# The GNN's two weight matrices applied to x before the aggregation instead of after it

## What was changed

The table holds (x - mean) W12 / deviation instead of the normalised x. During the sort TensorE transposes every bin's x (`x_turned`), takes the means from the transposed tiles by matmuls with a constant column (`x_means`), folds the centring into W12 (`centre`), and multiplies every bin with it (`project`); ScalarE copies the transposes to SBUF, scales the products into `acc` and splits them for the table. `rows`, `rows_T`, `linear` and `linear_add` go; in the experts' stage VectorE adds the bias to x (`x_and_bias`) and then the bin's accumulator (`rows_add`). `x_turned`, `x_means` and the combination of the weights now stand ahead of the sort's first step on TensorE. Six instead of 12 pieces of the experts' weights are split during the sort and the other pieces between the first gathered entries; 13 instead of 15 pairs of entries come before the first expert.

```diff
-            load_weights(range(W_FIRST + 4))
+            load_weights(range(4))
...
-            load_weights(range(W_FIRST + 4, NW))
+            load_weights(range(4, W_EARLY))
...
+            load_weights(range(W_EARLY, NW))
...
+            def x_transposed(n):
+                act.wait_ge(s["xT_done"], n + 1)
+                r = len(twos(n)) * P
+                nc.scalar.activation(xT(n), PT[:, n % 2, :].rearrange("p (k r) -> p k r", k=KD)[:, :, 0:r],
+                                     ACT.Copy).then_inc(s["xT_sb"], 1)
...
+            def projected(n):
+                act.wait_ge(s["proj_done"], n + 1)
+                for i, t in enumerate(twos(n)):
+                    nc.scalar.activation(acc[:, t, :], product(n)[:, i, :], ACT.Copy,
+                                         scale=xrs[:, t:t + 1]).then_inc(s["acc_set"], 1)
+                if n >= 4:
+                    act.wait_ge(s[f"nst_stored{n % 4}"], 16 * (n // 4))
+                act.wait_ge(s["acc_set"], twos(n)[-1] + 1)
+                w = len(twos(n))
+                nc.scalar.activation(nsx[:, 2 * (n % 4):2 * (n % 4) + w, 0:D], acc[:, 2 * n:2 * n + w, :],
+                                     ACT.Copy).then_inc(s["xnhi_ready"], 1)
+            def projected_low(n):
+                act.wait_ge(s["xnd_done"], n + 1)
+                w = len(twos(n))
+                nc.scalar.activation(nsx[:, 2 * (n % 4):2 * (n % 4) + w, D:2 * D], PN[:, 0:w, :],
+                                     ACT.Copy).then_inc(s["xnlo_ready"], 1)
...
+            for n in range(TWOS):
+                x_transposed(n)
+                count(n % 2 * COUNTS[1])
+            act.wait_ge(s["x_summed"], 1)
+            nc.scalar.activation(nmean[:], PL[:, 0, 0:BINS], ACT.Copy).then_inc(s["nmean_ready"], 1)
             act.wait_ge(s["prep_pe"], 1)
...
-            def rows(g):
...
-                for i in range(GS[g]):
-                    nc.scalar.activation(hs[:, i, :], accf[:, bass.ds(b[i] * D, D)], ACT.Copy).then_inc(s["hs_ready"], 1)
...
-                nc.scalar.activation(hT[:, :, 2 * half * P:2 * half * P + w], PQk[:, :, 0:w], ACT.Copy).then_inc(s["hT_sb"], 1)
...
-            def linear_add(g, half):
+            def x_and_bias(g, half):
                 n, par = len(bins_of(g, half)), g % 2
                 if half == 0:
                     dve.wait_ge(s[f"xt_in{par}"], loads_upto(g))
-                dve.wait_ge(s["lin_done"], halves_upto(g, half))
-                to = xt[:, par, 2 * half:2 * half + n, :].rearrange("p t d -> p (t d)")
-                V.tensor_tensor(to, to, PQ[:, 0:n * D], ALU.add).then_inc(s["x2_ready"], 1)
+                to = xt[:, par, 2 * half:2 * half + n, :]
+                V.tensor_tensor(to, to, b12[:].unsqueeze(1).broadcast_to([P, n, D]), ALU.add).then_inc(s["xb_ready"], 1)
+            def rows_add(g, half):
+                first, n = FIRST[g] + 2 * half, len(bins_of(g, half))
+                _, b = nc.values_load_multi_w_load_instructions(
+                    ordi[0:1, first:first + n], engines=[ENG.DVE], min_val=0, max_val=BINS - 1,
+                    skip_runtime_bounds_check_because=IN_RANGE)
+                dve.wait_ge(s["acc_done"], min(2 * pairs_upto(first + n), NENT))
+                dve.wait_ge(s["xb_ready"], halves_upto(g, half))
+                for i in range(n):
+                    to = xt[:, g % 2, 2 * half + i, :]
+                    ins = V.tensor_tensor(to, to, accf[:, bass.ds(b[i] * D, D)], ALU.add)
+                ins.then_inc(s["x2_ready"], 1)
...
+            def x_turned(n):
+                if n >= 2:
+                    pe.wait_ge(s["xT_sb"], n - 1)
+                for i, t in enumerate(twos(n)):
+                    for k in range(KD):
+                        last = T_.transpose(PT[:, n % 2, k * D + i * P:k * D + i * P + P], acc[:, t, k * P:(k + 1) * P],
+                                            ident[:])
+                last.then_inc(s["xT_done"], 1)
+            def x_means(n):
+                pe.wait_ge(s["xT_sb"], n + 1)
+                for i, t in enumerate(twos(n)):
+                    for k in range(KD):
+                        last = T_.matmul(PL[:, 0, t:t + 1], xT(n)[:, k, i * P:(i + 1) * P], negd[:, 0:1], start=k == 0,
+                                         stop=k == KD - 1)
+                if n == TWOS - 1:
+                    last.then_inc(s["x_summed"], 1)
...
+            def centre():
+                pe.wait_ge(s["prep_act"], KH + 2)
+                for m in range(KD):
+                    for k in range(KD):
+                        last = T_.matmul(PN[:, m, :], (cmat if k == m else negd)[:], W12[:, k, :], start=k == 0,
+                                         stop=k == KD - 1)
+                last.then_inc(s["prep_pe"], 1)
...
+            def project(n):
+                if n >= 2:
+                    pe.wait_ge(s["acc_set"], twos(n - 2)[-1] + 1)
+                for i in range(len(twos(n))):
+                    for k in range(KD):
+                        last = T_.matmul(product(n)[:, i, :], xT(n)[:, k, i * P:(i + 1) * P], W12[:, k, :], start=k == 0,
+                                         stop=k == KD - 1)
+                last.then_inc(s["proj_done"], 1)
             def rows_rest(pairs):
                 for n in pairs:
+                    if n + 1 < TWOS:
+                        project(n + 1)
                     pe.wait_ge(s["xnhi_ready"], n + 1)
-                    if n >= 2:
-                        pe.wait_ge(s["xnlo_ready"], n - 1)
+                    if n:
+                        pe.wait_ge(s["xnlo_ready"], n)
                     w = len(twos(n))
-                    T_.matmul(rest(n)[:, 0:w, :], ident[:], acc[:, 2 * n:2 * n + w, :], start=True, stop=False)
-                    T_.matmul(rest(n)[:, 0:w, :], nid[:], nsx[:, 2 * (n % 4):2 * (n % 4) + w, 0:D], start=False,
+                    T_.matmul(PN[:, 0:w, :], ident[:], acc[:, 2 * n:2 * n + w, :], start=True, stop=False)
+                    T_.matmul(PN[:, 0:w, :], nid[:], nsx[:, 2 * (n % 4):2 * (n % 4) + w, 0:D], start=False,
                               stop=True).then_inc(s["xnd_done"], 1)
...
+            pe.wait_ge(s["consts"], 22)
+            pe.wait_ge(s["x_in"], 16 * 5)
+            x_turned(0)
+            for n in range(TWOS):
+                if n + 1 < TWOS:
+                    x_turned(n + 1)
+                x_means(n)
+            pe.wait_ge(s["xT_sb"], TWOS)
+            prep()
             pe.wait_ge(s["diag"], 18)
...
+                if j == 1:
+                    centre()
...
-            def rows_T(g, half):
-                pe.wait_ge(s["hs_ready"], FIRST[g] + bins_of(g, half)[-1] + 1)
-                if half:
-                    pe.wait_ge(s["hT_sb"], halves_upto(g, 0))
-                elif g:
-                    pe.wait_ge(s["bo_added"], halves_upto(g, -1))
-                for i in bins_of(g, half):
-                    for k in range(KD):
-                        last = T_.transpose(PQk[:, k, i % 2 * P:(i % 2 + 1) * P], hs[:, i, k * P:(k + 1) * P], ident[:])
-                last.then_inc(s["hT_done"], 1)
-            def linear(g, half):
-                pe.wait_ge(s["hT_sb"], halves_upto(g + 1, -1))
-                if half:
-                    pe.wait_ge(s["x2_ready"], halves_upto(g, 0))
-                for i in bins_of(g, half):
-                    for k in range(KD):
-                        T_.matmul(PQ[:, (i % 2) * D:(i % 2) * D + D], hT[:, k, i * P:(i + 1) * P],
-                                  W12[:, k, :], start=k == 0, stop=False)
-                    last = T_.matmul(PQ[:, (i % 2) * D:(i % 2) * D + D], ones3[:], b3[:],
-                                     start=False, stop=True)
-                last.then_inc(s["lin_done"], 1)
...
-PRO_PAIRS = 15
-DUE = 3
-PRO_AT = {"rows_T": 9, "linear": 10, "shift": 11, "y_T": 12, "y_low": 13}
+PRO_PAIRS = 13
+DUE = 5
+BIAS_AT = 3
+XRS_AT = 8
+COUNTS = (28, 1, 1)
...
-W_FIRST = 12
+W_FIRST = 6
+W_EARLY = 16
...
-W_AT, w_all = shares([(1, "B", 6), (2, "A", 3), (2, "B", 3)])
-XN_AT, xn_all = shares([(4, "B", 4), (5, "A", 3), (5, "B", 5), (6, "A", 2), (6, "B", 6), (7, "A", 4), (7, "B", 1)])
+W_AT, w_all = shares([(7, "A", 5), (7, "B", 1)])
+XN_AT, xn_all = shares([(2, "B", 3), (3, "A", 1), (3, "B", 4), (4, "A", 1), (4, "B", 4), (5, "A", 2), (5, "B", 3),
+                        (6, "A", 1), (6, "S", 3), (6, "B", 3)])
...
```

More of the change, by code:

```diff
@@ L16 @@
+import itertools
 from contextlib import ExitStack
@@ L66, in need, with pairs_upto @@
     return BOUND * bins // BINS
+def pairs_upto(bins):
+    return -(-need(bins) // 2)
 def pairs_for(g):
-    return -(-need(FIRST[g + 1]) // 2)
+    return pairs_upto(FIRST[g + 1])
 def entry_plan():
@@ L89, in entry_plan @@
     plan = [[[next(order) for _ in place] for place in step] for step in plan]
+    for g in range(1, G):
+        if nhalf(g) == 2:
+            x = EX * (g - 1) + DUE - 1
```

(121 more changed lines are left out.)

199 lines of the change are left out of this document (62 added, 137 removed).

## The computation

```python
# x: 6250 x 256, 100000 edges (src, dst), dst skewed
def gnn(x, edge_row, edge_col, W1, b1, W2, b2):        # W1 256x512, W2 512x256
    agg = segment_sum(x[edge_col], edge_row, num_segments=6250)
    return ((agg + x) @ W1 + b1) @ W2 + b2
...
x = x + gnn(layernorm(x), src, dst, W1, b1, W2, b2)
x = x + ffn(layernorm(x))      # 8 experts: 256->256->256->256, batch norm + relu, softmax router, weighted sum
```

## The kernel as it stood

| | |
|---|---|
| time, median of 3 | 1627.49 us (1624.64 to 1631.41) |
| the profiled execution | 1633.35 us, span 1630.0 us |
| TensorE busy (matmul / weight load) | 1284.2 us (79%) / 829.4 us (51%) |
| VectorE / ScalarE / GpSimd busy | 1182.9 (73%) / 912.2 (56%) / 804.8 us (49%) |
| mean granted TensorE clock | 0.933 of full speed |

### One profiled run, no edit

How to read it: one execution, slowest core, us unless ns; L and a number is a source line. 1 busy time by engine, 2 the same in 40 slices (tenths; PEclk the granted TensorE clock), 3 DMA queues, 4 the chain that set the end, 5 groups by cost and what they waited for, 6 DMA issues and landing times. The chain is left out here.

```text
span 1630.0 us, 26379 instructions
## 1 busy us (share of the span) xinstructions
PE 1284.2 (79%) x8370; PEld 829.4 (51%) x8370; DVE 1182.9 (73%) x3421; ACT 912.2 (56%) x1737; POOL 804.8 (49%) x869
## 2 busy tenths in 40 slices
PE   0175874356877878899889988889888889899996
PEld 0144452245655545555555555555555555566665
DVE  9988987346667666777777777777777777787665
ACT  8959662235454444546545465554555546566777
POOL 1100007566656666666666666666666666654000
PEclk9987986587899899899999999999999999999999
DMA  9320224233233333333333324233333433323000
GB/s 291 98 78 1 78 82 148 83 89 103 85 99 90 90 113 90 109 91 88 114 89 114 90 86 115 85 114 88 92 112 91 115 87 91 114 79 91 1 17 14
DMA packets 82236, 150.87 MB, mean 93 GB/s; under 512 B 16855, under 2 KB 55034, under 8 KB 82100
## 3 DMA queue, kind: packets, MB, share of 16 engines
q0 software_dynamic: 39840, 108.84, 23.5%
q1 hardware_dynamic: 42260, 40.36, 7.8%
HBM read 129.87 MB, written 19.27 MB: 91 GB/s over the span
## 5 line engine op out<-in xcount | busy, mean ns | idle before, releaser
L490 POOL DMA_INDIRECT gbuf<-xn_hilo,dsti x830 | 787.2, 948 | 551.2 <-issue 201.6
L1430 PE MATMUL PA<-yT,wsplit 128*128 128x512 f16 (+3 forms) x1440 | 316.5, 362 | 14.1 <-DVE h L1093 10.3
L670 ACT ACTIVATE h<-PB,bnt,bns 128x512 f16<-128x512 f32 (+3 forms) x240 | 167.9, 699 | 284.2 <-remote 151.2
L1446 PE MATMUL PB<-h,wsplit 128*128 128x512 f16 (+3 forms) x1440 | 297.4, 343 | 8.7 <-issue 8.6
L659 ACT ACTIVATE h<-PA,bnt,bns 128x512 f16<-128x512 f32 (+3 forms) x240 | 167.3, 697 | 231.4 <-PE PA L1430 114.2
L1430 PEld LDWEIGHTS PA<-yT,wsplit 128*128 128x128 f16 x1440 | 141.2, 104 | 117.7 <-issue 23.6
L1093 DVE TENSOR_TENSOR h<-PA,h 128x512 f16<-128x512 f32 (+3 forms) x240 | 140.6, 588 | 74.3 <-ACT PA L660 52.3
L1099 DVE TENSOR_TENSOR h<-PB,h 128x512 f16<-128x512 f32 (+3 forms) x240 | 140.2, 588 | 69.7 <-ACT PB L671 60.2
L1446 PEld LDWEIGHTS PB<-h,wsplit 128*128 128x128 f16 x1440 | 136.0, 99 | 102.1 <-issue 15.7
L941 DVE TENSOR_SCALAR onehot<-iota_row,srel 128x128 f16<-128x128 f16 x830 | 179.1, 265 | 0.0
L1009 DVE TENSOR_TENSOR acc<-acc,PN 128x256 f32 x274 | 113.4, 414 | 72.9 <-remote 36.6
(11 more groups left out here) (243 smaller groups left out, 1901.0 us busy)
## 6 DMA issues: line engine op xcount, KB each, us to landing
gbuf<-xn_hilo,dsti POOLq DMA_INDIRECT x830
xt<-x_whole_bins SPq DMA_DIRECT2D x49, 128.0 KB
out<-xt SPq DMA_DIRECT2D x49, 128.0 KB
acc<-in_x SPq DMA_DIRECT2D x4, 1536.0 KB
x_whole_bins<-acc SPq DMA_DIRECT2D x4, 1536.0 KB, 12.0
xn_hilo<-xt SPq DMA_DIRECT2D x24, 256.0 KB, 2.1
h<-in_L_ffn_W SPq DMA_DIRECT2D x16, 256.0 KB
h<-in_L_ffn_Wo SPq DMA_DIRECT2D x8, 256.0 KB
```

The costliest lines, as they stand in the source:

```text
L490: pool.indirect_dma_start(gbuf[:, k % SLOTS, :], None, xn_dram, bass.IndirectOffsetOnAxis(dsti[:, k:k + 1], 0)).then_inc(gat[k % SLOTS], 16)
L670: nc.scalar.activation(h2[:, e % 2, 0, h, 0:w], PB[:, h, 0:w], ACT.Relu, bias=sh, scale=sc)
L1430: last = T_.matmul(PA[:, h, 0:w], wsp[0][:, e, k, wp, h * P:(h + 1) * P], yT[:, g % 2, yp, k, 0:w], start=n == 0, stop=n == 5)
L1446: last = T_.matmul(PB[:, h, 0:w], wsp[1][:, e, k, wp, h * P:(h + 1) * P], h1[:, e % 2, yp, k, 0:w], start=n == 0, stop=n == 5)
```

## Forecast, written ahead of the run

The prediction took TensorE to bound the experts' stage: 1627 - 75 (experts' stage) - 12 (between the sort and the second L1) + 30 (sort) gives 1570 us, range 1538 to 1602.

## Timing with the edit

The edit hardly moved the run time (+0.32%).

The changed kernel takes 1630.27 us (median of 31 runs), the kernel before 1624.88 us (31 runs on the same chips): a ratio of 1.0032, with a 95% interval of 1.0025 to 1.0040. The profiled execution of the changed kernel spans 1629.3 us against 1630.0 us, so the two traces can be laid side by side: they end together and differ in between. Ratios compare executions in the chip's fast state; one execution of the kernel before with half of its gathers took 2677.57 us, in the slow state, and is left out of that run's ratio.

A forecast was written before the change was run, and what follows sets the result against it.

The forecast's parts named there:

- In the experts' stage TensorE sets the pace: Experts' stage, 600 to 800 us: TensorE, busy 175 of 200 us against VectorE 143 and GpSimd 127, was taken as the bound.
- the 75 us: Experts' stage: gain expected from TensorE's removed work of 90 us, less some waiting for VectorE or for gathers.
- 90 us: Experts' stage, 320 to 1560 us: TensorE's linear matmuls with idle before them, row transposes and bias rows, all removed.
- The 30 us of the sort: Sort: total loss expected from a later first step and stalls in later levels, less work gone from levels 1 and 2.
- 27 us for a later first step: Start of the sort: transposes, means and combined weights on TensorE move the first step from 72.7 to about 100 us.
- 7 for work gone from the early levels: Sort levels 1 and 2: 7 us come back because weights and preparation leave them.
- 10 of stalls: Later sort levels: some 55 us of projections meet little free time on TensorE and VectorE, costing 10 us.
- The 12 us between the sort and the second L1: Up to the second L1 at 317 us: gain of 12 us from the dropped chain, despite 18 instead of 12 weight pieces.
- The rival that was named: Sort and experts' stage: new work delays the sort and the stage returns less, for 1655 us; slower overall was given 0.05.
- Its second half: Experts' stage: paced by VectorE and the gathers, it returns only 60 us.
- its first half: Sort: 55 us of projections and 45 us of transposes and means all delay it, as its VectorE has no slack.

## Review

### Why the prediction was wrong

The prediction was 1570 us, 1538 to 1602, from 1627 - 75 (experts' stage) - 12 (between the sort and the second L1) + 30 (sort). The traces give -28.5, -4.3 and +32.1 us, together -0.7 us, and the medians 1630.27 against 1624.88 us.

**Main cause of the measured outcome.** From its first gather on this kernel advances at the pace of its 830 gathers, one in 1.50 us. The change starts the first gather 32 us later, because the means and transposes of x stand ahead of the sort's first step on TensorE, and from there to the last gather it gains only 12 us (one in 1.496 instead of 1.510 us). Both halves were run: with 98 one-column matmuls of the means replaced by one, the kernel took 1598 us, 30 us less; with every second gather left out and the other engines' instructions unchanged, the changed kernel took 1388 us and the one before 1401 us. By what a gather holds the stage up is not shown.

**"In the experts' stage TensorE sets the pace" failed, and with it the 75 us.** It was read from a busy share: TensorE 175 of 200 us, VectorE 143, GpSimd 127. The engine with the highest share was not the bound: with half of the gathers the same instructions of TensorE filled 97 to 99% of the stage, and 15 to 16% of the time went. With the removed work put back at its old places beside all gathers, the time grew by 24 us. The sign was in the trace before: TensorE has 25 us of 200 idle in an in-order stream, a third of it in waits without a named releaser ahead of entries' matmuls, and 46 of 50 of these waits end 0.10 us behind a VectorE instruction that has read a matmul bank. Of the measured 28.5 us between the second L1 and the end, the pace of the gathers gives 12 less the 4 us won before the second L1. The other 21 us come behind the last gather, where 112 instead of 133 us are left. They are not the removed work, since with it put back 114 us are left. The programs' plans suggest why: with `DUE` 5 instead of 3 the last entries stand two steps later among the experts (step 109 instead of 107 of 120), so fewer steps are left when the gathers end. This part was not run by itself.

**The removed work was also over-priced.** 51.5 + 16.5 + 13.1 us of busy rows and 8.8 us of idle were added up to 90 us. Where TensorE does pace both kernels (every second gather left out) the stage is only 50 us shorter: 4.8 us for each group of four bins. A likely reason, not run by itself: records overlap, so the 278 ns of a bias row are not 278 ns of the stream (entries' matmuls of the same 256 columns, 272 ns long, follow each other in 0.11 us), and the idle ahead of a line need not go with the line.

**The 30 us of the sort were right in size, by terms that partly cancelled.** The sum was 27 us for a later first step, less 7 for work gone from the early levels, plus 10 of stalls. The first gather came 32 us late. The first step slipped by 37 us, not 27: a pair of bins takes 2.45 us of TensorE, not 1.8, since eight one-column records take 1.56 us, not 1.1. The 10 us of stalls in the later levels did not come; VectorE's other waits for the same rows fell from 11.1 to 5.7 us, and the sort from its first matmul to the first gather took 5 us less. That the sum met the 32 us is in part luck.

**The 12 us between the sort and the second L1 were 4.3 us.** The shorter chain is in the program, but ScalarE waits up to 12 us for a piece of the weights (317 us in the trace), of which 18 instead of 12 now arrive beside the gathers.

**The rival that was named** (1655 us) had the experts' stage paced by VectorE and the gathers. Its second half is near what happened, in that the gathers count. VectorE's busy time does not, since with its additions cut from 256 to 64 columns the kernel took 1649 us on a chip where the kernel before took 1646 us. It priced the effect at a loss of 15 of 75 us, which was too little, and its first half, the sort delayed by all 100 us of new work, did not happen.

**What of the rate is settled.** It is not the bytes: with 512 instead of 1024 bytes for each row the time stayed (1628 us). It is not the number of gathers in flight: with 14 instead of 18 ahead the lag from a gather to its matmul fell from 23 to 17 us and the time stayed (1626 us). It is not the arrival of the tiles: the last packet of a gather ends 2.4 us after its start (2.2 us with 512 bytes a row), 20 us ahead of its matmul. The Trainium skill agrees: "DMA: Bandwidth & Descriptors", in its anatomy of one DMA of the gpsimd path, puts a fixed part of about 2 us beside bytes over 436 GB/s, by which 128 KB take 2.3 us, as an estimate. "Perfetto Trace Analysis" of the Trainium skill, on DMA instructions of GpSimd, says that the profiler ends such a row when the descriptors are generated and not when the data has moved, which fits rows of 0.95 us and last packets at 2.4 us. And it is not GpSimd's own limit, since gathers follow each other in 1.25 us where GpSimd waits for nothing, and it waits 249 of 1240 us for TensorE's slots. What is left is a ring: TensorE waits for VectorE to free a bank, VectorE and GpSimd wait for TensorE, and with all gathers GpSimd's waits end 2.7 to 2.9 us after the record of TensorE's matmul, against 0.27 us with half of them. What links this delay to the gathers, and whether it goes by gather or by row, stays open: the rows of a gather were not varied. TensorE's work has some part in the pace: with the 90 us of rows back a gather came every 1.54 us, against 1.52 us in another run of the changed kernel's stream on the same chip.

### What to carry to other kernels

Before taking work off the busiest engine, test whether the stage hangs on it. Here a busy share of 88% was read as the bound, and 90 us of that engine's rows were worth 24 us. Halving another stream's count while the engines' instructions stay (830 gathers to 415) is a cheap test of whether it sets the pace; smaller rows and fewer slots then rule out bytes and depth. A wait without a named releaser ahead of a gathered tile's matmul does not prove that the tile is late: compare the end of its packets with the start of the matmul (2.4 against 23 us here), and list all that the program waits for there. Where the stage keeps its pace whatever is taken away, what counts is when it starts, so nothing costly belongs on the way to its first item.

### What the runs showed of the hardware

- An f32 matmul with one moving column is not small: eight records of 128x128 by 1 column took 1.56 us, 0.20 us each, on TensorE at full granted clock (1.00), against 0.22 us for an f32 transpose with 128 columns (four in 0.89 us). 98 such matmuls for 49 columns of means cost the kernel 30 us.
- A stream of indirect gathers of 128 rows ran at one in 1.49 to 1.54 us in every run that kept all of them, with 1024 or 512 bytes a row (99 or 56 GB/s in all), and with 18 or 14 issued ahead. GpSimd's rows show 0.95 us each and gaps of 0.30 us where it waits for nothing, and the last packet of a gather ended 2.4 us after its start (2.2 us with 512 bytes a row). With half of the gathers the kernels took 15 and 16% less.
- With all gathers GpSimd's waits of over 0.5 us for a slot ended 2.7 to 2.9 us (median) after the end of TensorE's record for the matmul that frees it, in the kernel before and the changed one; with half of the gathers 0.27 us.
- With every second gather left out TensorE was 97 to 99% busy from 600 to 800 us at a granted clock of 1.00. In the two kernels with all gathers, at 82 to 90% busy in stretches of 200 us between 600 and 1400 us, it was 0.93 to 0.99.
